# Spacing a core's indirect row transfers by small additions in place of landing waits, and spreading attention's reciprocals by chunks of rows

## The chip, the cores and the metric

One Trainium2 chip, one of its eight cores. The metric is the device time of one execution in microseconds (us); lower is better. Engines are named as in the profile: PE is TensorE, PEld its weight loads, DVE VectorE, ACT ScalarE, POOL GpSimd, SP SyncE (it only issues transfers here).

## What is computed

The reference is one layer of a hybrid network on x of shape 4 x 1024 x 256, in float32:

```python
x = x + attn_a(_layernorm(x), w_qkv, w_out, ln_scale, ln_bias)
x = x + ffn(_layernorm(x), gate_w, w1, w2, shared_w1, shared_w2)
x = x + attn_b(_layernorm(x), delta, alpha, beta, gamma)
x = x + ffn(_layernorm(x), gate_w, w1, w2, shared_w1, shared_w2)
```

`attn_a` is causal attention with 16 heads of 16 columns. Query and key are rotated, normalised per head (mean and variance over the 16 columns, then a scale and a bias), multiplied, raised to the fourth power, masked and divided by their row sum. `attn_b` is a long convolution along the batch axis of length 4 with a silu behind it. `ffn` is a mixture of 16 experts (top 6 by a softmax, inner width 176) beside a shared expert of width 352. Each token's six expert outputs are summed with the routing weights.

## The kernel before, in words

**Two parts.** `attention` writes x1, then `feed_forward` does both mixtures and the convolution between them. Both parts are written out by hand as one program for each engine, with semaphores between them.

**Attention.** The work is 4 batches x 2 halves of the heads = 8 units of 40 items (an item is a block of scores for a pair of heads). TensorE makes the scores of item n (line 697), ScalarE squares them (369), VectorE (474) or GpSimd (329) squares again, GpSimd masks the diagonal blocks (334), and TensorE multiplies by the values 8 items later (718). Between the items stand the turns of the next unit, at slots that `turns` gives. P projects, VectorE's `rotate` multiplies by cosines and sines (513, 514), C subtracts the mean (636, 637), V makes the variances (645), and R spreads their reciprocals back over the columns. The normalised q and k lie in `cs` and `sq` as four chunks c of 512 tokens: chunks 0 and 1 are q, chunks 2 and 3 are k. ScalarE's `high` (408) and VectorE's `low` (532) split them in two parts, `high` three and `low` four slots after their R. SyncE's `place` then writes q (j = 0) to DRAM and, when that has landed, reads it back in another order of partitions (273, 277), and then does the same for k (j = 1). The `rotate` of the next unit waits until all four writes of a unit have landed, because it overwrites the same tiles. Of the first unit, `place_first` copies q and k within the on-chip memory (231).

**How R works before.** `deviation` (404) leaves the roots in `rec`, 128 partitions x 128 tokens: the 32 rows 32c to 32c + 31 belong to chunk c, eight rows for each of four tiles of 128 tokens. `invert` takes the reciprocal (518) and multiplies it by `quarter`, a 0/1 table, into `apart` (520): 512 columns in which chunk c's columns are zero outside chunk c's rows. `spread_out` (654) is one product of 128 rows and 512 columns for each tile t of tokens; it gives tile t of all four chunks. So `standard` (527), `high` and `low` work on tile t of all four chunks, and q is complete only when k is: `place` waits for the fourth `low`.

**The second part.** A list of 630 items drives all engines, made by the planner `ffn_schedule` when the program is built, with costs and due times of its own (it counts 3.5 for each unit of row transfers). An item is a block of 128 rows for one expert (R, 474 of them), half a block of the shared expert (S, 128) or a gate alone (L, 28). R and S items have one silu each (1353). For item n, TensorE multiplies by the gate and up weights (1749), transposes the rows two items ahead (1717), multiplies by the down weights of item n - 3 (1778) and transposes the activations of item n - 1 (1758). ScalarE has four instructions for an R item: the silu, the copy of the transposed rows (1346), the copy of the output (1375) and the rounded activations (1360). VectorE has the product (1516, 1517) and the rest of the activations (1522), and between the items the routing, the statistics and the sums.

**Row transfers.** 16 tiles of 512 tokens (8 for each mixture) are routed in 6 groups of 3 or 2 tiles (tiles 0 to 2, 3 to 5, 6 and 7, 8 to 10, 11 to 13, 14 and 15; the text counts the groups from 0). For each tile and each of its four 128-token blocks GpSimd runs `scatter`: six indirect transfers (1312), one for each choice, put 128 rows of 1 KB where their expert's blocks lie in DRAM. When a group's blocks are done, `gather` (1328) brings six rows for each token back, and VectorE sums them (1622). Six such transfers are called a unit in what follows; there are 64 of each kind. The kernel waits for landing before each unit: a scatter until all earlier ones of its group have landed, a gather until the gather before it has. Between units stand 24 roots (`root`, lines 1294 to 1300), four small instructions for the layer norms. GpSimd works through the list `POOL` in its written order.

## Time and profile before

| | |
|---|---|
| median of 3 runs | 2511.2 us (2502.8 to 2515.9) |
| the profiled execution | 2504.8 us |
| its span, first to last instruction | 2503.1 us |
| busy: TensorE, VectorE, ScalarE, GpSimd | 2051.7, 1375.1, 1209.4, 1110.4 us |
| mean granted TensorE clock | 0.922 |
| instructions in the span | 42895 |

Attention takes about the first 700 us of the span, the second part the rest. Busy time leaves out register, branch, semaphore and transfer-issuing instructions of all engines but GpSimd, whose indirect transfers are shown as instructions (DMA_INDIRECT). "Idle before" is the time in which the engine had nothing running before an instruction, and the name behind the arrow is what came last; "issue" means that nothing visible was late, "remote" that the releaser is not in the trace.

### The profile page before, as it was taken

The numbers are of one execution on the slowest core, as the hardware profiler recorded it, in microseconds if no ns is written. First come the engines' busy times: TensorE is split into PE (matmuls) and PEld (weight loads), VectorE is DVE, ScalarE is ACT, GpSimd is POOL, SyncE is SP. The second block draws the span as 40 slices with busy tenths as digits, with TensorE's granted clock in tenths as the row PEclk, the third lists the DMA queues.
The fourth block names the chain that finished last, engine by engine and source line by source line (L and its number), as shares of the span: only waits on it lengthen the run. The fifth ranks groups of instructions, "written<-read, shape, count | busy, mean of one in ns | idle before, by whom it ended". The sixth has DMA issues, their size and how long they took to land.

```text
span 2503.1 us, 42895 instructions
## 1 busy us (share of the span) xinstructions
PE 2051.7 (82%) x11606; PEld 1388.6 (55%) x11606; DVE 1375.1 (55%) x3818; ACT 1209.4 (48%) x3024; POOL 1110.4 (44%) x1284
## 2 busy tenths in 40 slices
PE   5868887987768887899889987888985667898896
PEld 3324433433256654677567765666764555676674
DVE  3747776878756542243577532566753342555545
ACT  2645665766644433455356533454543333454442
POOL 1434453455715666501540166365346465315424
PEclk8888998999869988999999998999998789999998
DMA  4187668654155444434554355455543545546523
GB/s 111 31 220 162 137 180 216 141 93 94 25 163 158 154 160 162 161 121 134 158 161 135 108 173 162 139 176 161 161 154 126 161 150 176 169 144 186 158 91 101
DMA packets 262460, 361.39 MB, mean 144 GB/s; under 512 B 51552, under 2 KB 226976, under 8 KB 261536
## 3 DMA queue, kind: packets, MB, share of 16 engines
q1 hardware_dynamic: 224608, 256.36, 36.7%
q0 software_dynamic: 36864, 100.71, 12.1%
q10 hardware_dynamic: 768, 1.57, 0.5%
q8 instruction: 115, 1.88, 0.3%
q14 instruction: 105, 0.86, 0.1%
HBM read 209.34 MB, written 180.22 MB: 156 GB/s over the span
## 4 chain that ended last, share of the span: by engine, by line
PE 50%; issue 6%; another core or an unknown queue 5%; POOL 3%; ACT 3%; DVE 3%; DMA 2%; DVEq 0%; ACTq 0%; POOLq 0%; SPq 0%
PE ffn_psum L1749 26%; PE ffn_psum L1778 12%; PE ffn_psum L1717 5%; PE ffn_psum L1758 5%; POOL rows L1328 2%; POOL xs L1312 1%; ACT xt L1346 1%; DMA rows<-ys,idx 1%; DMA xs<-xn,idx 1%; PE ffn_psum L1730 0%; ACT sg L1353 0%; PE ffn_psum L1794 0%; DVE al L1522 0%; ACT ah L1360 0%
## 5 line engine op out<-in xcount | busy, mean ns | idle before, releaser
L1749 PE MATMUL ffn_psum<-w,xt 128*128 (+1 forms) x2152 | 776.8, 486 | 22.8 <-issue 21.7
L1328 POOL DMA_INDIRECT rows<-ys,idx x384 | 376.9, 981 | 521.5 <-DMA ys<-yo 235.2
L1522 DVE TENSOR_TENSOR al<-ffn_psum,ah 128x256 fp32r<-128x256 f32 x602 | 254.5, 423 | 470.5 <-ACT ah L1360 354.3
L1778 PE MATMUL ffn_psum<-wd,ah 128*128 (+1 forms) x1806 | 461.3, 324 | 29.2 <-DVE al L1522 22.8
L1749 PEld LDWEIGHTS ffn_psum<-w,xt 128*128 128x128 f32 x2152 | 384.2, 199 | 173.3 <-issue 66.2
L1353 ACT ACTIVATE sg<-ffn_psum 128x176 f32<-128x176 f32 x602 | 193.9, 322 | 467.6 <-PE ffn_psum L1749 336.1
L1312 POOL DMA_INDIRECT xs<-xn,idx x288 | 281.2, 976 | 232.7 <-DVE idx L1570 80.8
L474 DVE TENSOR_TENSOR a<-a 128x1024 f32<-128x1024 f32 (+2 forms) x304 | 326.8, 1101 | 91.7 <-ACT a L369 91.5
L1717 PE MATMUL ffn_psum<-f_ident,xin 128*128 128x128 f32 x948 | 193.7, 288 | 191.8 <-ACT xt L1346 120.4
L369 ACT ACTIVATE a<-attn_psum 128x1024 f32<-128x1024 f32 (+1 forms) x320 | 290.2, 942 | 121.7 <-PE attn_psum L697 121.1
L1778 PEld LDWEIGHTS ffn_psum<-wd,ah 128*128 128x128 f32 x1806 | 313.2, 197 | 51.2 <-DVE al L1522 30.3
L1375 ACT ACTIVATE yo<-ffn_psum 128x256 f32<-128x256 f32 x522 | 201.9, 387 | 256.1 <-PE ffn_psum L1778 155.9
L1717 PEld LDWEIGHTS ffn_psum<-f_ident,xin 128*128 128x128 f32 x948 | 131.5, 147 | 348.7 <-ACT xt L1346 158.7
L1778 PE MATMUL ffn_psum<-wd,al 128*128 (+1 forms) x1204 | 322.0, 288 | 0.0
L1516 DVE TENSOR_TENSOR ac<-sg,ffn_psum 128x64 f32<-128x64 f32 x602 | 130.4, 217 | 340.7 <-ACT sg L1353 209.3
L1360 ACT ACTIVATE ah<-ffn_psum 128x256 fp32r<-128x256 f32 x602 | 232.1, 386 | 115.5 <-remote 54.1
L1346 ACT ACTIVATE xt<-ffn_psum 128x256 f32<-128x256 f32 x566 | 221.6, 391 | 111.0 <-PE ffn_psum L1717 57.7
L334 POOL TENSOR_SCALAR_AFFINE_SELECT a<-a 128x256 f32<-128x256 f32 x256 | 183.6, 732 | 152.9 <-DVE a L474 143.5
L1758 PE MATMUL ffn_psum<-f_ident,ac 128*128 128x128 f32 x1204 | 235.5, 278 | 9.1 <-DVE ac L1517 8.5
L1778 PEld LDWEIGHTS ffn_psum<-wd,al 128*128 128x128 f32 x1204 | 236.1, 196 | 0.0
L329 POOL TENSOR_TENSOR a<-a 128x256 f32<-128x256 f32 x128 | 115.0, 898 | 202.4 <-ACT a L369 202.3
L1517 DVE TENSOR_TENSOR ac<-sg,ffn_psum 128x176 f32<-128x176 f32 x602 | 198.8, 330 | 0.7 <-issue 0.5
(193 smaller groups left out, 2370.9 us busy)
## 6 DMA issues: line engine op xcount, KB each, us to landing
xin<-xs SPq DMA_DIRECT2D x474, 128.0 KB
ys<-yo SPq DMA_DIRECT2D x474, 128.0 KB
acc<-x SPq DMA_DIRECT2D x24, 512.0 KB
qt<-by_head SPq DMA_DIRECT2D x42, 256.0 KB, 8.4
kt<-by_head SPq DMA_DIRECT2D x42, 256.0 KB, 8.5
xs<-x SPq DMA_DIRECT2D x3, 2944.0 KB, 20.5
by_head<-sq SPq DMA_DIRECT2D x14, 512.0 KB, 8.1
by_head<-cs SPq DMA_DIRECT2D x14, 512.0 KB, 8.8
```

What stands on the lines that cost most here:

```text
L369: act.activation(a[:, n % RA, :, 0:width(u)], S(n)[:, :, 0:width(u)], ACT.Square).then_inc(s_q1, 1)
L474: dve.tensor_tensor(t, t, t, ALU.mult).then_inc(s_a, 1)
L1312: pool.indirect_dma_start(xs[g % 3][0:NBK[g] * P, :], bass.IndirectOffsetOnAxis(at, 0), xn(q)[:, b, :], None).then_inc(s_sc[g], 16)
L1328: pool.indirect_dma_start(rowset(q, b)[:, k, :], None, ys[g % 3][0:NBK[g] * P, :], bass.IndirectOffsetOnAxis(at, 0)).then_inc(s_rows[j % 4 ...
L1346: act.activation(xt[:, i % 3], XT, ACT.Copy).then_inc(s["x"], 1)
L1360: act.activation(ah[:, f % 2], AT(f), ACT.Copy).then_inc(s["ah"], 1)
L1375: act.activation(yo[:, m % NY], Y(m), ACT.Copy).then_inc(s["y"], 1)
L1522: dve.tensor_tensor(al[:, f % 2], AT(f), ah[:, f % 2].bitcast(F32), ALU.subtract).then_inc(s["al"], 1)
L1717: last = pe.transpose(XT[:, k * P:(k + 1) * P], of[:, k * P:(k + 1) * P], ident[:])
L1749: last = pe.matmul(GU(n)[:, 0:wide], x[:, k * P:(k + 1) * P], of(k), start=k == 0, stop=k == KE - 1)
L1758: last = pe.transpose(AT(f)[:, at:at + P], ac[:, f % 2, lo:lo + P], ident[:])
L1778: last = pe.matmul(Y(m), a[:, part * P:part * P + P], of(i), start=opens and j == 0, stop=closes(n) and j == len(terms) - 1, skip_group_ch ...
```

## The change

The landing waits of `scatter` and `gather` go. Behind each of their 768 transfers stands `space`: GpSimd adds the 128 x 128 tile `ident` to itself into a tile that nobody reads, after waiting for the `space` before the last transfer. `ident` is waited for once at the start. In attention, `invert` is the reciprocal alone; R works by chunk c in place of tile t: `spread_out` makes four products of 32 rows and 128 columns, one for each tile, on the 32 rows of chunk c. `standard`, `high` and `low` work on one whole chunk, and `place` waits for the second `low` of a unit before q and for the fourth before k. The order of all engines' lists stays. What else differs is the shape of the constants.

```diff
@@ -95,13 +95,11 @@
-
-        rec, apart = t_odd[:, 0, 0:P], t_odd[:, 1, :]
+        rec = t_odd[:, 0, 0:P]
         centre, turned = consts[:, 2 * N:2 * N + P], consts[:, 2 * N + P:2 * N + 2 * P]
-        spread = consts[:, 2 * N + 2 * P + G * 32:2 * N + 2 * P + G * 32 + G * P].rearrange("p (i m) -> p i m", i=G)
-        quarter = consts[:, 2 * N + 2 * P + G * 32 + G * P:]
+        spread = consts[:, 2 * N + 2 * P + G * 32:].rearrange("p (i m) -> p i m", i=G)
...
@@ -261,7 +258,7 @@
 
             def place(w, j):
 
-                sp.wait_ge(s_lo, 4 * w + 4)
+                sp.wait_ge(s_lo, 4 * w + 2 * j + 2)
                 if w >= 2:
                     sp.wait_ge(s_s, ITEMS * (w - 1))
                 high = sq[:, 2 * j:2 * j + 2, :].rearrange("p c n -> p (c n)")
...
@@ -290,7 +287,7 @@
                     for y in range(2, 4):
                         residual_in(b - 1, y)
                 if unit < 0:
-                    sp.wait_ge(s_lo, 4)
+                    sp.wait_ge(s_lo, 2)
                     place_first(sp, 0)
                 elif unit < NU - 1:
                     for j in range(2):
...
@@ -403,10 +400,9 @@
                 act.wait_ge(s_t, n + 1)
                 act.activation(rec, T(n)[:, 0:P], ACT.Sqrt, bias=head_eps[:]).then_inc(s_ta, 1)
 
-            def high(unit, t):
-                act.wait_ge(s_td, N_TD[TURN[unit, "R", t] + 1])
-                act.activation(sq[:, :, t * P:(t + 1) * P].bitcast(F32R), cs[:, :, t * P:(t + 1) * P], ACT.Identity,
-                               bias=affine[:, 1:2]).then_inc(s_hi, 1)
+            def high(unit, c):
+                act.wait_ge(s_td, N_TD[TURN[unit, "R", c] + 1])
+                act.activation(sq[:, c, :].bitcast(F32R), cs[:, c, :], ACT.Identity, bias=affine[:, 1:2]).then_inc(s_hi, 1)
 
             def values_in(unit, i):
                 n = TURN[unit, "VV", i]
...
@@ -515,22 +511,17 @@
 
             def invert(unit):
                 dve.wait_ge(s_ta, N_TA[TURN[unit, "V", 0] + 1])
-                dve.reciprocal(rec, rec).then_inc(s_inv, 1)
-                dve.wait_ge(s_inv, unit + 2)
-                dve.tensor_tensor(apart.rearrange("p (c n) -> p c n", c=4), rec.unsqueeze(1).to_broadcast([P, 4, P]),
-                                  quarter.unsqueeze(2).to_broadcast([P, 4, P]), ALU.mult).then_inc(s_r, 1)
-
-            def standard(unit, t):
-                n = TURN[unit, "R", t]
+                dve.reciprocal(rec, rec).then_inc(s_r, 1)
+
+            def standard(unit, c):
+                n = TURN[unit, "R", c]
                 dve.wait_ge(s_t, n + 1)
-                of = cs[:, :, t * P:(t + 1) * P]
-                dve.tensor_tensor(of, of, T(n).rearrange("p (c n) -> p c n", c=4), ALU.mult).then_inc(s_td, 1)
-
-            def low(unit, t):
-                dve.wait_ge(s_hi, 4 * (unit + 1) + t + 1)
-                of = cs[:, :, t * P:(t + 1) * P]
-                dve.scalar_tensor_tensor(out=of.bitcast(F32R), in0=of, scalar=affine[:, 1:2],
-                                         in1=sq[:, :, t * P:(t + 1) * P], op0=ALU.add, op1=ALU.subtract).then_inc(s_lo, 1)
+                dve.tensor_tensor(cs[:, c, :], cs[:, c, :], T(n), ALU.mult).then_inc(s_td, 1)
+
+            def low(unit, c):
+                dve.wait_ge(s_hi, 4 * (unit + 1) + c + 1)
+                dve.scalar_tensor_tensor(out=cs[:, c, :].bitcast(F32R), in0=cs[:, c, :], scalar=affine[:, 1:2],
+                                         in1=sq[:, c, :], op0=ALU.add, op1=ALU.subtract).then_inc(s_lo, 1)
 
             def residual(unit, y):
                 b = unit // 2 - 1
...
@@ -646,12 +637,14 @@
                                          start=t == 0, stop=t == G - 1, skip_group_check=True)
                 last.then_inc(s_t, 1)
 
-            def spread_out(unit, t):
-
-                n = TURN[unit, "R", t]
+            def spread_out(unit, c):
+                n = TURN[unit, "R", c]
                 pe.wait_ge(s_r, unit + 2)
                 bank_free(n)
-                pe.matmul(T(n), spread[:, t, :], apart, start=True, stop=True).then_inc(s_t, 1)
+                for t in range(G):
+                    last = pe.matmul(T(n)[:, t * P:(t + 1) * P], spread[32 * c:32 * c + 32, t, :], rec[32 * c:32 * c + 32, :],
+                                     start=True, stop=True)
+                last.then_inc(s_t, 1)
 
             def project_values(unit, i):
                 n = TURN[unit, "VV", i]
...
@@ -1286,6 +1280,7 @@
                                channel_multiplier=-1).then_inc(s["made"], 1)
             pool.memset(zero[:], 0.0).then_inc(s["zero"], 1)
             pool.wait_ge(s["zero"], 1)
+            pool.wait_ge(s["const"], 16)
 
             def root(which, q):
                 k = ROOT[which, q]
...
@@ -1299,18 +1294,26 @@
                 pool.wait_ge(s["minus"], k + 1)
                 pool.tensor_tensor(minus, minus, r, ALU.mult).then_inc(s["root"], 1)
 
+            spaces = [0]
+
+            def space():
+
+                spaces[0] += 1
+                if spaces[0] > 1:
+                    pool.wait_ge(s["space"], spaces[0] - 1)
+                pool.tensor_tensor(spaced[:], ident[:], ident[:], ALU.add).then_inc(s["space"], 1)
+
             def scatter(q, b):
                 g = GROUP[q]
                 if b == 0 and q == GROUPS[g][0]:
                     pool.wait_ge(s["idx"], g + 1)
                     if g >= 3:
                         pool.wait_ge(s["t"], XIX(LAST[g - 3]) + 1)
-                if local(q, b):
-                    pool.wait_ge(s_sc[g], 16 * TOPK * local(q, b))
                 for k in range(TOPK):
                     at = idx[:, g % 3, local(q, b), k:k + 1]
                     pool.indirect_dma_start(xs[g % 3][0:NBK[g] * P, :], bass.IndirectOffsetOnAxis(at, 0), xn(q)[:, b, :],
                                             None).then_inc(s_sc[g], 16)
+                    space()
 
             def gather(q, b):
                 g, j = GROUP[q], B * q + b
...
@@ -1321,12 +1324,11 @@
                             pool.wait_ge(s_sc[i], SCATTERED[i])
                 if j >= 4:
                     pool.wait_ge(s["sum1"], j - 3)
-                if j:
-                    pool.wait_ge(s_rows[(j - 1) % 4], 16 * TOPK * ((j - 1) // 4 + 1))
                 for k in range(TOPK):
                     at = idx[:, g % 3, local(q, b), k:k + 1]
                     pool.indirect_dma_start(rowset(q, b)[:, k, :], None, ys[g % 3][0:NBK[g] * P, :],
                                             bass.IndirectOffsetOnAxis(at, 0)).then_inc(s_rows[j % 4], 16)
+                    space()
 
             for what, i, j in POOL:
                 if what == "root":
```

## Rows read from the trace of the kernel before

**Rows 1.** The page: busy times, and the chain that ended last, by engine.
```profile
PE 2051.7 (82%) x11606; PEld 1388.6 (55%) x11606; DVE 1375.1 (55%) x3818; ACT 1209.4 (48%) x3024; POOL 1110.4 (44%) x1284
...
PE 50%; issue 6%; another core or an unknown queue 5%; POOL 3%; ACT 3%; DVE 3%; DMA 2%; DVEq 0%; ACTq 0%; POOLq 0%; SPq 0%
```

**Rows 2.** Groups of ScalarE: count | busy us, mean ns | idle before, releasers.
```profile
L1375 ACT ACTIVATE yo<-ffn_psum 128x256 f32<-128x256 f32 x522 | 201.9, 387 | 256.1 <-PE ffn_psum L1778 155.9 <-remote 75.0 <-issue 17.9
L1353 ACT ACTIVATE sg<-ffn_psum 128x176 f32<-128x176 f32 x602 | 193.9, 322 | 467.6 <-PE ffn_psum L1749 336.1 <-issue 81.4 <-remote 47.3
```

**Rows 3.** Stretches, line 1353 alone: length, ScalarE busy (count), clock, DMA share, GB/s.
```profile
1060.00:1160.00 100.00, 14.31 (x46) 1.00 0.39 119
...
1837.00:1956.00 119.00, 8.06 (x25) 0.81 0.37 133
...
758.00:1055.00 297.00, 31.06 (x96) 0.93 0.48 160
...
sum 1200.00, ACT 126.30; mean ACT 18.04
```

**Rows 4.** Stretches, all engines: PE, PEld, DVE, ACT, POOL busy (count), clock, DMA.
```profile
979.00:993.00 14.00, 7.55 (x30) 5.19 (x30) 1.78 (x6) 1.97 (x6) 9.60 (x10) 0.75 0.45 158
...
1254.90:1262.80 7.90, 7.72 (x34) 5.41 (x33) 7.01 (x15) 4.28 (x14) 5.68 (x5) 0.78 0.59 176
...
1181.10:1188.00 6.90, 6.90 (x30) 4.69 (x29) 1.15 (x4) 1.36 (x4) 4.48 (x5) 0.79 0.67 189
...
1060.00:1160.00 100.00, 100.00 (x590) 78.73 (x589) 40.30 (x136) 56.98 (x182) 0.00 (x0) 1.00 0.39 119
...
2477.10:2485.10 8.00, 5.08 (x29) 4.00 (x29) 4.22 (x13) 2.13 (x7) 5.64 (x5) 1.00 0.52 162
```

**Rows 5.** GpSimd in order of time: start, us, instruction [idle before <-releaser].
```profile
801.53 1.04 POOL L1312 DMA_INDIRECT xs<-xn,idx  x1 [0.16 <-issue]
...
810.57 0.96 POOL L1312 DMA_INDIRECT xs<-xn,idx  x1 [1.67 <-DMA xs<-xn,idx]
...
815.63 0.96 POOL L1312 DMA_INDIRECT xs<-xn,idx  x1 [0.30 <-issue]
816.90 0.96 POOL L1312 DMA_INDIRECT xs<-xn,idx  x1 [0.30 <-issue]
817.87 0.22 POOL L1294 TENSOR_TENSOR f_rstd<-f_mv,f_eps 128x4 f32<-128x4 f32 x1
```

**Rows 6.** Line 329 alone: ns min/median/max, first and last start.
```profile
L329 POOL TENSOR_TENSOR a<-a x128: 606/722/1679, 64.4 to 681.0; 128x256 f32<-128x256 f32 x128
```

**Rows 7.** GpSimd's waits: us in total, times, longest us.
```profile
POOL rows L1328 <- DMA rows<-ys,idx: 114.0, 42, 4.7
...
POOL xs L1312 <- DMA xs<-xn,idx: 79.3, 41, 5.6
...
POOL xs L1312 <- DMA xs<-rows,idx: 25.7, 14, 3.7
```

**Rows 8.** SyncE's queue in order of time, one unit of attention.
```profile
518.51 0.34 SPq L273 DMA_DIRECT2D by_head<-sq  x1
...
522.46 2.66 SPq L277 DMA_DIRECT2D qt<-by_head  x6
525.23 0.36 SPq L273 DMA_DIRECT2D by_head<-sq  x1
...
539.49 2.66 SPq L277 DMA_DIRECT2D kt<-by_head  x6
```

**Rows 9.** TensorE's waits: us in total, times, longest us.
```profile
PE attn_psum L636 <- DVE sq L514: 41.5, 7, 13.4
...
PE attn_psum L697 <- DMA kt<-by_head: 13.8, 2, 12.5
```

**Rows 10.** VectorE in order of time: the second `low` of the same unit.
```profile
511.21 0.75 DVE L532 SCALAR_TENSOR_TENSOR cs<-cs,affine,sq 128x512 fp32r<-128x512 f32 x1
```

**Rows 11.** Line 654 alone: ns min/median/max, first and last start.
```profile
L654 PEld LDWEIGHTS attn_psum<-t_odd,rope_sb x64: 186/189/337, 39.6 to 583.4; 128*128 128x128 f32 x64
L654 PE MATMUL attn_psum<-t_odd,rope_sb x64: 592/596/1220, 39.6 to 583.9; 128*128 128x512 f32 x64
```

8 lines of the change are left out of this document (4 added, 4 removed).

## The prediction

> **What bounds the kernel now.** I read the page first, then ScalarE's waits, then tables by stretch, then single instructions. The page shows TensorE busy for 82% of the span and half of the chain that ended last. The chain also spends 6% on "issue" and 5% on "another core or an unknown queue" [rows 1]. On a program with one core that second name can only mean a wait the profile cannot place. ScalarE's groups carry the same two names, in the table as "issue" and "remote": 128.7 us before its silus and 92.9 us before its output copies [rows 2]. So the question is when ScalarE stands still although nothing visible is late.
>
> The second part runs one list of 630 items, and 602 of them have exactly one silu (line 1353). Counting silus in a stretch therefore counts items. With no row transfer on GpSimd, 46 items pass in 100 us, 2.17 us each. In the seven stretches in which GpSimd issues row transfers, 1200 us together, the silus take 126.30 us; at 322 ns each [rows 2, 3] that is 392 items, 3.06 us each. An item costs 0.89 us more whenever row transfers run, 349 us in all.
>
> The table of engines shows the form of this loss. In a quiet stretch ScalarE starts 1.8 instructions a microsecond (182 in 100 us). In an ordinary unit of six transfers it starts 4 in 6.9 us. Where two units follow each other without a landing wait (a change of group skips it; there are five such places) it starts 6 in 14 us, which at four to an item is 9.3 us an item. In seven units of 128 some transfer was longer than usual, so that six starts took 6.9 us or more in place of 6.3. There ScalarE started 75 instructions in 54.8 us; the first and the last of the seven are shown, 14 in 7.9 us and 7 in 8.0 us [rows 4]. A stretch of only 10 to 20% in the pitch more than doubled ScalarE's rate. That speaks for something that fills up at the present pitch and not at a slightly longer one. VectorE was busier than usual in these seven, so the evidence is not clean.
>
> GpSimd's own rhythm: transfers start 1.27 us apart (1.25 to 1.27 over the trace), and the next unit starts after a landing wait of 1.67 us. An arithmetic instruction starts right behind a transfer, and the transfer behind it starts 0.16 us after its end and lasts 1.04 us [rows 5].
>
> **The change, part by part.** *The spacer.* Each of 768 transfers gets an addition of 128 columns. No such addition is in the trace. Below it lies the one of 4 columns, 0.19 to 0.22 us [rows 5], above it the product of 256 columns, 0.606 us at least and 0.722 in the median [rows 6]. By columns between the two least values it is 0.40 us. The pitch becomes 1.04 + 0.40 + 0.16 = 1.60 us; with the short one it is 1.4, with the median of the long one 1.9. Its semaphore wait names the addition before the last transfer, long done: nothing. The addition of `ident` needs a constant that lands in the first microseconds of this part: nothing, as GpSimd's first root waits for VectorE anyway.
>
> The product's median stands 0.12 us above its least, beside a busy VectorE [rows 6]. The Trainium skill (SBUF — State Buffer, Who interferes with whom) says that a VectorE instruction with two SBUF inputs and a GpSimd instruction that reads SBUF lock each other out, which speaks against an addition in this place. By that rule some of the 384 weighted sums of gathered rows would wait for an addition or hold one up.
>
> I keep 0.40 us and leave the 0.12 to the range.
>
> *The landing waits.* A scatter's unit now takes five pitches of 1.26, a last transfer of 0.96 and a wait of 1.9 us (105.0 us in 55), 9.2 us; a gather's 5 x 1.25 + 0.95 + 2.7 (114.0 us in 42) = 9.9 us [rows 7]. Both become 6 x 1.60 = 9.6 us. In the seven stretches, 52 scatter units lose 0.4 us each (+21) and 64 gather units win 0.3 (-19). The root between units (four small instructions, 1.6 us) was hidden in a landing wait and no longer is, some ten times: +16. Together the seven stretches grow from 1200 to about 1215 us.
>
> *What ScalarE makes of it.* The pace in these stretches lies between the quiet 2.17 and the worst, 9.3 us [rows 3, 4]. The nearest rows are the seven stretched units: 1.37 instructions a microsecond at four to an item is 2.9 us, at a mean pitch of about 1.4. At 1.60 every transfer has slack, so I take 2.7. Then 1215 us hold 450 items where 392 passed, and 58 items less remain at 2.17 us: -126, with the longer stretches -111 us.
>
> *Where GpSimd is the bound.* Between 1837 and 1956 us only 25 items pass [rows 3]: the blocks of group 4 wait for its twelve scatter units. Here a faster ScalarE gives nothing, and the units cost 12 x 0.4 and one root, +6 us. The last 80 us are eight gathers in a row behind the last blocks: -2.
>
> *Attention, the placing of q and k.* Now SyncE writes q out only after the fourth `low`; in the unit shown q is written at 518.51, read back at 522.46, k written at 525.23, and only at 539.49 has k landed [rows 8]. VectorE may not overwrite these tiles before, in `rotate`. TensorE waits 41.5 us behind it, and once 12.5 us for k itself [rows 9]. The new order works by chunks, so q is complete after the second `low`, which ended at 511.96 [rows 10], 6.5 us before the write. In the other units the distance is 6.1 to 7.9 us. The two later `low`s keep their places, so k's write stands behind the same 14 us of q's traffic, only earlier. The removed multiplication of 512 columns costs about what `low` does, 0.75 us [rows 10], once a unit. So all ends some 7 us sooner. Of the 41.5 us, 3.5 belong to the first unit and 6.4 of the longest wait (13.4) stay: -31. The 12.5 shrink by 7. The queue past which this moves is SyncE's alone; nothing else stands in it there.
>
> *Attention, TensorE.* A spread was one product of 512 columns in two passes, 0.6 us each, with two weight loads of 0.19 us [rows 11]. It becomes four of 128 columns on 32 rows: the same columns, but eight loads. The bounds are 0 (loads hidden) and 6 x 0.19 = +1.1 us (none hidden). I take +0.3, as loads mostly run beside products (the page has them at 55% beside TensorE's 82%) [rows 1]: 32 x 0.3 = +10 us. VectorE's and ScalarE's work by chunk has the same elements as by token tile: nothing.
>
> **Sum**: -111 + 6 - 2 - 31 - 7 + 10 = -135 us, from 2504.8 us of the profiled execution (span 2503.1) to 2370. That execution lies 6.4 us under the median of the three runs, so I say 2376.
>
> **Rivals.** *Rests, not pitch* (0.17). What ScalarE lives on may be the landing pause: the trains of twelve, which have no pause inside, are the worst places. An unbroken train at 1.60 would then be one long bad place: 21% of the time (0.33 of 1.60 us) at the quiet pace, the rest at 9.3 us an item, 5.5 us together. 1215 us would hold 221 items, 171 more remain at 2.17 us: +371 +15 +6 -2 -28, 2870 us. It decides from a pace above 3.2 us an item, where the loss eats attention's gain. For it: the trains of twelve. Against it: the seven stretched units [rows 4].
>
> *Attention alone* (0.18). ScalarE's standstill has another cause than the transfers' pitch, or the loss goes with their number. The pace stays 3.06: 1215 us hold 5 items more, -11 +15, and with +6 -2 and attention's -28 the sum is -20: 2491, or 2475 to 2505 with the bounds of the spacer and the loads. The Trainium skill (SBUF — State Buffer, Who interferes with whom) has ScalarE never waiting on anyone and no contention between DMA and a compute engine. By that rule this is the outcome; the tables of [rows 3] speak against it.
>
> *Full relief* (0.10). The pace falls to 2.3: 528 items, 136 fewer to do later, -295 +15. But then GpSimd's 128 x 9.6 = 1229 us become the bound in more places; with a quarter lost to that it is -210 and -24: 2277.
>
> *The change does nothing that shows* (0.05). Additions stretch under VectorE's load to eat what ScalarE wins, and k's write stays behind other traffic: 2505 to 2515.
>
> **How the numbers follow.** The forecast has 0.50, for 2376, with 2320 to 2440 as its own range from a pace of 2.4 to 3.0. About 0.5% is what a measurement of this kernel tells from no change. Faster: 0.50 + 0.10 + 0.13 of attention alone (its 2491 is 0.8% under the median) = 0.73. Within: 0.05 + 0.05 = 0.10. Slower: 0.17. The range of 2300 to 2560 leaves out most of the full relief and most of the slower rival, some 0.2.
>
> **What would show it.** Right: in the profile after, the additions last about 0.4 us and transfers start 1.6 us apart; silus in stretches with transfers come every 2.7 us; the 221 us that silus and output copies stand under the two unplaced names halve; TensorE's 41.5 us behind `rotate` fall to about 10; the stall before group 4 grows a little. Wrong: additions beyond 0.7 us; ScalarE idle before most instructions through whole groups; q written no sooner after the second `low`; weight loads of the spread that TensorE waits for.

## The result, and the profile after

The changed kernel takes 2265.5 us in the median of nine runs (2258.9 to 2283.0), the kernel before 2510.6 us in ten: a ratio of 0.9034 (0.9011 to 0.9057), 245 us less. That is below the range given (2300 to 2560) and 110 us under the forecast. The profiled execution took 2263.2 us, its span is 2261.4.

The page of the changed kernel, busy times and the chain that ended last; against [rows 1] the unplaced 5% is gone, and GpSimd heads the chain:

```profile
PE 1994.6 (88%) x11798; PEld 1394.5 (62%) x11798; DVE 1419.9 (63%) x3810; ACT 1220.8 (54%) x3024; POOL 1456.6 (64%) x2052
...
POOL 34%; PE 27%; issue 5%; DVE 2%; DMA 1%; ACT 1%; SPq 0%; POOLq 0%; ACTq 0%; DVEq 0%
```

Silus in stretches (line 1355 of this kernel; length, ScalarE busy and count, clock, DMA share, GB/s). The row from 1180 to 1287 has no row transfers; the sum is that of the eight stretches with transfers, without the scatters before group 4 and the last eight gathers:

```profile
718.00:1031.00 313.00, 43.35 (x137) 0.99 0.56 186
1056.00:1180.00 124.00, 16.12 (x51) 0.99 0.62 187
1288.00:1403.00 115.00, 15.87 (x50) 1.00 0.59 197
1180.00:1287.00 107.00, 14.86 (x47) 1.00 0.37 115
...
1403.00:1611.00 208.00, 23.68 (x75) 0.93 0.60 183
...
sum 1064.00, ACT 135.51; mean ACT 16.94
```

In the first scatters 137 items pass in 313 us, 2.28 us each, where the kernel before took 3.09 [rows 3]. That is TensorE's own pace: the stretch without transfers has 2.28 too, with VectorE's routing in it. In all eight it is 429 items, 2.48 us each; the same transfers took 1083 us before, in eleven pieces:

```profile
sum 1083.00, ACT 111.59; mean ACT 10.14
```

These are 344 items (3.15 us each). So 85 more items pass in 19 us less: 85 x 2.17 + 19 = 203 us. The second part, from the first scatter to the end, shrank from 1744.8 to 1543.2 us (the spans less the first scatter's start): 202. The first scatter tells attention's share (line of the scatter: ns min/median/max, first and last start), 758.3 us before, now 40.1 us earlier:

```profile
L1314 POOL DMA_INDIRECT xs<-xn,idx x288: 985/986/1897, 718.2 to 1909.2; - x144
```

GpSimd in order of time, answering to [rows 5], and all additions (line 1304):

```profile
803.21 0.99 POOL L1314 DMA_INDIRECT xs<-xn,idx  x1 [0.17 <-issue]
804.23 0.41 POOL L1304 TENSOR_TENSOR spaced<-f_ident 128x128 f32<-128x128 f32 x1
804.81 0.98 POOL L1314 DMA_INDIRECT xs<-xn,idx  x1 [0.17 <-issue]
...
L1304 POOL TENSOR_TENSOR spaced<-f_ident x768: 403/408/1197, 719.5 to 2251.9; 128x128 f32<-128x128 f32 x192
```

Addition 0.41, pitch 1.60 us here. Waits (us in total, times, longest us):

```profile
ACT sg L1355 <- issue: 109.1, 132, 3.6
...
PE ffn_psum L1719 <- DMA xin<-xs: 54.8, 1, 54.8
...
ACT yo L1377 <- issue: 49.5, 186, 2.4
...
DVE sq L509 <- DMA by_head<-cs: 15.6, 3, 7.1
...
PE attn_psum L690 <- DMA kt<-sq: 11.9, 1, 11.9
...
PE attn_psum L627 <- DVE sq L510: 9.2, 3, 4.1
...
PE attn_psum L690 <- DMA kt<-by_head: 1.9, 1, 1.9
```

"Remote" has gone from ScalarE's waits; "issue" has grown beside TensorE that is 98% busy (308.5 of 314 us in the first scatters), and costs nothing there. In attention, SyncE's queue and the second `low` (line 523) of one unit, answering to [rows 8, 10]:

```profile
481.33 0.74 DVE L523 SCALAR_TENSOR_TENSOR cs<-cs,affine,sq 128x512 fp32r<-128x512 f32 x1
```

```profile
482.10 0.34 SPq L270 DMA_DIRECT2D by_head<-sq  x1
...
486.05 2.67 SPq L274 DMA_DIRECT2D qt<-by_head  x6
488.83 0.36 SPq L270 DMA_DIRECT2D by_head<-sq  x1
...
504.80 2.66 SPq L274 DMA_DIRECT2D kt<-by_head  x6
```

q is written 0.03 us after the second `low` has ended, where 6.5 us lay between. k is written 6.7 us behind q, as before, and read back 16.0 us behind that, where it had been 14.3.

### The profile page after: what moved, and what is told of

It is laid out like the page before. It is cut to its first block, busy times and chain, and to the rows that moved or that the text cites. A ratio compares the mean times of both kernels' runs of the same rounds, so it can differ in the third digit from the quotient of the medians.

```text
span 2261.4 us, 43979 instructions
## 1 busy us (share of the span) xinstructions
PE 1994.6 (88%) x11798; PEld 1394.5 (62%) x11798; DVE 1419.9 (63%) x3810; ACT 1220.8 (54%) x3024; POOL 1456.6 (64%) x2052
## 3 DMA queue, kind: packets, MB, share of 16 engines
q1 hardware_dynamic: 224608, 256.35, 40.1%
q10 hardware_dynamic: 768, 1.57, 0.4%
## 4 chain that ended last, share of the span: by engine, by line
POOL 34%; PE 27%; issue 5%; DVE 2%; DMA 1%; ACT 1%; SPq 0%; POOLq 0%; ACTq 0%; DVEq 0%
POOL rows L1329 15%; PE ffn_psum L1751 14%; POOL spaced L1304 10%; POOL xs L1314 8%; PE ffn_psum L1780 7%; PE ffn_psum L1760 2%; PE ffn_psum L1719 2%; DMA rows<-ys,idx 0%; POOL f_rstd L1292 0%; DMA ys<-yo 0%; PE ffn_psum L1732 0%; PE ffn_psum L1796 0%; PE ffn_psum L1794 0%; DMA acc<-x 0%; DVE al L1524 0%
## 5 line engine op out<-in xcount | busy, mean ns | idle before, releaser
L1751 PE MATMUL ffn_psum<-w,xt 128*128 (+1 forms) x2152 | 746.6, 470 | 10.9 <-issue 10.4
L1780 PE MATMUL ffn_psum<-wd,ah 128*128 (+1 forms) x1806 | 450.4, 318 | 63.6 <-DVE al L1524 60.9
L1751 PEld LDWEIGHTS ffn_psum<-w,xt 128*128 128x128 f32 x2152 | 373.6, 194 | 141.7 <-issue 30.7
L1314 POOL DMA_INDIRECT xs<-xn,idx x288 | 288.6, 1002 | 128.6 <-DVE idx L1572 81.5
L1780 PEld LDWEIGHTS ffn_psum<-wd,ah 128*128 128x128 f32 x1806 | 304.2, 192 | 89.1 <-issue 58.9
L1304 POOL TENSOR_TENSOR spaced<-f_ident 128x128 f32<-128x128 f32 x768 | 332.8, 433 | 18.3
L1780 PE MATMUL ffn_psum<-wd,al 128*128 (+1 forms) x1204 | 315.4, 283 | 0.0
L326 POOL TENSOR_TENSOR a<-a 128x256 f32<-128x256 f32 x128 | 120.2, 939 | 192.3 <-ACT a L366 192.3
L1719 PE MATMUL ffn_psum<-f_ident,xin 128*128 128x128 f32 x948 | 183.9, 276 | 66.1 <-DMA xin<-xs 54.8
L1780 PEld LDWEIGHTS ffn_psum<-wd,al 128*128 128x128 f32 x1204 | 229.6, 191 | 0.0
```

The lines of the kernel that those rows point to most:

```text
L1304: pool.tensor_tensor(spaced[:], ident[:], ident[:], ALU.add).then_inc(s["space"], 1)
L1314: pool.indirect_dma_start(xs[g % 3][0:NBK[g] * P, :], bass.IndirectOffsetOnAxis(at, 0), xn(q)[:, b, :], None).then_inc(s_sc[g], 16)
L1719: last = pe.transpose(XT[:, k * P:(k + 1) * P], of[:, k * P:(k + 1) * P], ident[:])
L1751: last = pe.matmul(GU(n)[:, 0:wide], x[:, k * P:(k + 1) * P], of(k), start=k == 0, stop=k == KE - 1)
L1780: last = pe.matmul(Y(m), a[:, part * P:part * P + P], of(i), start=opens and j == 0, stop=closes(n) and j == len(terms) - 1, skip_group_ch ...
```

## Experiments: which part of the change, and which half of the second

The runs met several chips, of two kinds: on those of `e5` to `e8`, `s1` to `s3` and `m1` the kernel before takes 2510 to 2516 us, on those of `e1` to `e4`, `p1` to `p4`, `m2` and `m3` 2549 to 2571. Below, these are the quicker and the slower chips. Ratios are to the kernel before on the same chip.

**Each part alone.** `e1` has the spaced transfers and the old attention, `e2` the new attention and the old transfers.

> Spaced transfers without landing waits, attention as before. Theory pitch (ScalarE is held up when row transfers start 1.27 us apart and is free at 1.6): the second part takes as long as in the changed kernel, and only attention's 40 us (first scatter at 758 in place of 718 us) are missing, so 2305 us (2290 to 2325). Rival attention (half or more of the 245 us comes from attention's new order, by a better start of all that follows): 2390 us or more.

> Attention by chunks of 32 rows, row transfers as before. Theory pitch: only attention's 40 us are won, 2470 us (2455 to 2485), and ScalarE is held in the transfer stretches as before, about 3 us an item. Rival attention: 2390 us or less.

Measured 2306.5 us and 2512.2 us, beside 2555.1: ratios 0.903 (0.899 to 0.907) and 0.986 (0.980 to 0.992). The first fits to 2 us. `e2` lies above its range, but that range was set for a quicker chip: it is 43 us under the kernel before beside it, where 40 were expected. `e1`'s second part takes 1547.5 us, and `p2` below, also on a slower chip, has 1543.2, just as the changed kernel on a quicker one; `e2`'s takes 1783.5 us against 1744.8. So what differs between the two kinds is mainly the loss beside unspaced transfers, and kernels that are fully spaced compare across them.

**Neither wait nor addition; both.**

```diff
-                    space()
```

> The landing waits stay away and the additions go too, so that nothing parts one transfer from the next. Theory pitch: all units look like the trains of twelve of the kernel before. 128 units of 7.6 us make 975 us of transfers; at 9.3 us an item they hold 105 items where 392 passed in 1200 us; 287 items at 2.17 us more, 225 us less of stretches and 40 us of attention give 2870 us (above 2600 in any case). Rival landing waits (it is their removal that frees ScalarE and GpSimd; the additions only cost): 2200 to 2260 us, faster than the changed kernel.

```diff
+                if local(q, b):
+                    pool.wait_ge(s_sc[g], 16 * TOPK * local(q, b))
...
+                if j:
+                    pool.wait_ge(s_rows[(j - 1) % 4], 16 * TOPK * ((j - 1) // 4 + 1))
```

> The additions stay and the landing waits come back. Theory pitch: ScalarE stays free in the transfer stretches, 2.3 us an item; a unit grows from 9.5 to some 10.5 to 11 us, 130 to 190 us for 128 units, of which about half shows, as GpSimd heads a third of the chain: 2355 us (2300 to 2420). Rival landing waits: back near the kernel before less attention's 40 us, 2450 us or more, with ScalarE at 3 us an item.

Without both: 2856.5 us, ratio 1.118 (1.112 to 1.123). The forecast of 2870 was met to 0.5%, in part by luck, as its price of 9.3 us an item is that of the one window in [rows 4]. In all five trains of twelve of the kernel before, 74.5 us together, ScalarE starts 58 instructions, which is 5.1 us an item. Here the trains grow longer, and the longest runs at 18.2. A train of 72 scatters in it, silus first, then all engines in the same train (PE, PEld, DVE, ACT, POOL):

```profile
860.00:951.00 91.00, 1.55 (x5) 0.58 0.32 120
```

```profile
862.00:882.00 20.00, 10.16 (x44) 6.62 (x42) 2.94 (x12) 6.87 (x15) 15.12 (x17) 0.82 0.38 139
882.00:902.00 20.00, 5.37 (x13) 3.06 (x13) 4.18 (x12) 1.09 (x3) 15.12 (x17) 0.50 0.24 99
902.00:922.00 20.00, 1.43 (x5) 1.14 (x5) 0.42 (x1) 0.77 (x2) 15.25 (x16) 0.50 0.40 141
```

TensorE itself stands in this train, and nothing that the profile shows is late:

```profile
918.05 0.79 PE L1778 MATMUL ffn_psum<-wd,ah 128*128 128x256 f32 x2 [16.88 <-issue]
```

Five items in 91 us, and TensorE's granted clock falls to its lower level (0.50 is 1.2 GHz) as TensorE stands. With both: 2456.9 us, ratio 0.962. The first scatters keep 2.32 us an item (154 in 358 us), so the landing wait takes nothing from the relief; but it makes the stretches of transfers 1466 us long in place of 1254. Of the 190 us by which the span is longer, 182 lie behind the first scatter. The time lies where the rival had it (2450 or more), the pace does not (3 us an item), so the rival falls too. The expectation that half of the longer units would show was wrong: a unit takes 11.4 us, longer than expected, and with TensorE at its own pace GpSimd is the bound nearly throughout. So both halves are needed: the additions free the other engines, and going without the landing wait pays for them.

**How wide, and where.** The same additions with other widths (`e5`, `e6`, `p3`, `e7`; in `e7` each row is read twice), on one partition (`e8`), of 256 columns behind every second transfer (`p1`), and four of 128 behind the sixth and none elsewhere (`s2`). The added lines are those of `e5`, `e6`, `p3`, `e7` (two), `e8`, `p1` (which has `e7`'s addition) and `s2`, in this order; the `.then_inc` behind each addition is left out:

```diff
-                pool.tensor_tensor(spaced[:], ident[:], ident[:], ALU.add)
+                pool.tensor_tensor(spaced[:, 0:4], ident[:, 0:4], ident[:, 0:4], ALU.add)
+                pool.tensor_tensor(spaced[:, 0:64], ident[:, 0:64], ident[:, 0:64], ALU.add)
+                pool.tensor_tensor(spaced[:, 0:96], ident[:, 0:96], ident[:, 0:96], ALU.add)
+                twice = ident[:].unsqueeze(1).to_broadcast([P, 2, P])
+                pool.tensor_tensor(spaced[:].rearrange("p (t n) -> p t n", t=2), twice, twice, ALU.add)
+                pool.tensor_tensor(spaced[0:1, :], ident[0:1, :], ident[0:1, :], ALU.add)
...
+                if k % 2 == 0:
+                    return
...
-                    space()
+                for _ in range(4):
+                    space()
```

> Each addition has 4 columns in place of 128: some 0.2 us, a pitch of 1.40 us, units of 8.4 us, 145 us less of GpSimd in all. Theory low threshold (any gap ahead of a transfer frees ScalarE): about half of the 145 us shows, 2190 us (2150 to 2230). Rival gradual (what the seven stretched units of the kernel before showed at a mean pitch of 1.4, 2.9 us an item): 1075 us of transfers hold 371 items where 1256 us held 481; 110 more at 2.17 and 181 us less of stretches give 2320 us (2280 to 2500).

> Each addition has 64 columns: some 0.3 us, a pitch of 1.48 us, units of 8.9 us, 80 us less of GpSimd. Theory low threshold: 2225 us (2200 to 2250). Rival gradual: ScalarE takes 2.5 to 2.6 us an item in the transfer stretches and eats the 80 us, 2265 us or more.

> Each addition has 96 columns: 0.355 us, pitch 1.54, 38 us less of GpSimd than with 128. Between 64 columns (2399 us) and 128 (2265 us). If the pace follows the gap as above, 0.51 us gives 2.4 starts a transfer, 2.6 us an item where TensorE and GpSimd want 2.3 to 2.7: 2285 us (2255 to 2320). Rival threshold (128 is far above what is needed): 2245 us.

> Each addition has 256 columns (the 128 twice): some 0.63 us, a pitch of 1.83, units of 11 us. Both theories have ScalarE quite free, 2.3 us an item or less; GpSimd takes 190 us more and heads the chain. A unit of 11 us is what the kernel with additions and landing waits had, so 2430 us (2400 to 2480). If ScalarE were still held a little at 1.6, this would show as shorter stretches per item than 2.28 in the first scatters.

> Each addition works on one partition of 128 columns: it lasts as long (0.40 us) but moves a 128th of the data. Theory time (only the pitch counts): 2265 us (2250 to 2280). Rival load (an addition of 128 partitions, by its reads and writes of the on-chip memory, holds back something that would disturb ScalarE): ScalarE is held again, 2350 us or more.

> An addition of 256 columns (0.62 us) behind every second transfer, none behind the others: pitches of 1.27 and 1.83 us in turn, 1.55 in the mean, near the 1.59 of the changed kernel. Theory gap (ScalarE gets through in proportion to the time that a gap exceeds 0.3 us, and may use it later: gaps of 0.30, 0.36, 0.46 and 0.56 us gave it 0.3, 1.1, 2.0 and 2.8 or more starts a transfer in the first scatters): a pair gives over 5 starts, as two spaced transfers do, 2265 us (2240 to 2300). Rival every transfer (a transfer right behind another holds ScalarE whatever follows): 2400 us or more.

> No addition between the six transfers of a unit, four additions behind the last: a unit of about 7.6 + 1.9 = 9.5 us, as in the changed kernel, with the gap in one piece. Theory place (what a gap gives can be used only shortly after; this is the kernel before with an addition in place of the landing wait): about 3.1 us an item in the transfer stretches, 2450 us (2400 to 2500). Rival mean (only the mean pitch counts, as the pairs came out like the 96 columns): 2265 to 2300 us.

The pitch is that of the 72 scatters of the second routed group in a row (their length by 72); us an item in the first scatters, `e3`'s in its long train:

| kernel | addition us | pitch us | us an item | median us | ratio (95%) |
|---|---|---|---|---|---|
| `e3`, none | - | 1.27 | 18.2 | 2856.5 | 1.118 (1.112 to 1.123) |
| `e5`, 4 columns | 0.207 | 1.41 | 5.5 | 2717.4 | 1.082 (1.078 to 1.086) |
| `e6`, 64 | 0.301 | 1.49 | 2.9 | 2399.5 | 0.957 (0.952 to 0.962) |
| `p3`, 96 | 0.354 | 1.54 | 2.6 | 2340.6 | 0.913 (0.909 to 0.918) |
| `e8`, 128 on one partition | 0.388 | 1.57 | 2.26 | 2257.5 | 0.899 (0.896 to 0.903) |
| changed kernel, 128 | 0.408 | 1.59 | 2.28 | 2265.5 | 0.903 (0.901 to 0.906) |
| `e7`, 256 | 0.623 | 1.81 | 2.34 | 2413.2 | 0.960 (0.956 to 0.962) |
| `p1`, 256 in every second gap | 0.62 | 1.55 | 2.7 | 2338.6 | 0.913 (0.909 to 0.916) |
| `s2`, four at the end | 4 x 0.40 | 1.54 | 2.9 | 2437.9 | 0.972 (0.968 to 0.976) |

(`p1`'s pitch is the mean of 1.27 and 1.83.) Two rows behind the table, silus in the first scatters of `e5` and of `s2`:

```profile
716.00:930.00 214.00, 12.32 (x39) 0.72 0.36 126
...
717.50:1023.70 306.20, 33.90 (x105) 0.96 0.49 163
```

Both expectations of `e5` fell: not 2190 nor 2320 but 2717. `e6` and `p3` came out slower than expected too (2.9 us an item for 2.5 to 2.6; 2341 us for 2285), `p1` between its two theories (2339 us, for 2265 or above 2400); `e7`, `e8` and `s2` lie in their ranges. Time falls steeply up to a pitch of 1.57 and rises beyond it with GpSimd's own length. `e3`, `p3` and `p1` ran on slower chips, where held stretches cost more; that is worth 45 us in the kernel before, so the 75 us between `p3` and the changed kernel are not the chip's alone. A 128th of the data gives the same relief, so it is the time of the addition that counts and not what it moves. `p1`, at the mean pitch of `p3`, gives its time: a bare pair does no more harm than its mean pitch, if the gap behind it is long. Over six transfers that no longer holds: `s2` has the mean pitch of its neighbours, but its first scatters run at 2.9 us an item, close to the kernel before, and its second part is only 31 us shorter than there. The gap in one piece is what a landing wait had given.

With the addition on one partition, VectorE's busy time falls as well:

```profile
PE 1989.2 (88%) x11798; PEld 1390.1 (62%) x11798; DVE 1394.8 (62%) x3810; ACT 1219.9 (54%) x3024; POOL 1445.1 (64%) x2052
```

That is 25.1 us under the changed kernel for the same VectorE instructions. The change is in the sums of gathered rows, whose inputs lie in on-chip memory; without additions (`e3`), with those of one partition (`e8`) and with those of 128 (the changed kernel), a sum takes 478, 527 and 575 ns:

```profile
L1622 DVE SCALAR_TENSOR_TENSOR ysh_sb<-rows,wt,ysh_sb 128x256 f32<-128x256 f32 x144 | 68.8, 478 | 0.0
...
L1624 DVE SCALAR_TENSOR_TENSOR ysh_sb<-rows,wt,ysh_sb 128x256 f32<-128x256 f32 x144 | 75.9, 527 | 0.0
...
L1624 DVE SCALAR_TENSOR_TENSOR ysh_sb<-rows,wt,ysh_sb 128x256 f32<-128x256 f32 x144 | 82.8, 575 | 0.0
```

By the lock rule of the Trainium skill (SBUF — State Buffer, Who interferes with whom), which the prediction weighed, an addition that reads SBUF and a VectorE instruction with two SBUF inputs hold each other up; the sums agree. By the same rule the lock is held for the whole instruction, so one partition for 0.388 us should cost nearly as much as 128 for 0.408; it costs half, and why stays open. The second part takes 1529.2 us in `e8` and 1543.2 in the changed kernel. The shorter additions alone would give that (768 x 0.02 = 15 us of GpSimd), so what VectorE's part in it is these runs do not tell.

**Bytes or issue.** `p4` is `e3` with scatters that carry a quarter of each row.

```diff
-                    pool.indirect_dma_start(xs[g % 3][0:NBK[g] * P, :], bass.IndirectOffsetOnAxis(at, 0), xn(q)[:, b, :],
+                    pool.indirect_dma_start(xs[g % 3][0:NBK[g] * P, :].rearrange("r (f n) -> (r f) n", f=4), bass.IndirectOffsetOnAxis(at, 0), xn(q)[:, b, 0:64],
```

> No additions and no landing waits, and the scatters carry only 64 of the 256 columns of each row (the rows land packed in the first quarter of the group's slots, so the experts' inputs are not the reference's); gathers stay whole. Theory issue (what GpSimd does to send off a transfer holds ScalarE): scatter trains as without additions before, over 10 us an item in the long ones, 2850 us (2800 to 2880). Rival bytes (the moved rows hold it): the scatter trains run at 2.3 us an item and only gathers are slow, 2550 us or less.

2860.5 us in two runs, ratio 1.116. Silus in the same train:

```profile
869.00:961.00 92.00, 1.57 (x5) 0.60 0.14 43
```

Still five items, at 43 in place of 120 GB/s. So for scatters the moved bytes don't matter (gathers stayed whole); what is left is the sending off of a transfer, or the number of its pieces, which is the same.

**Attention.** `p2` is the changed kernel with q waiting for the fourth `low` again.

```diff
-                sp.wait_ge(s_lo, 4 * w + 2 * j + 2)
+                sp.wait_ge(s_lo, 4 * w + 4)
...
-                    sp.wait_ge(s_lo, 2)
+                    sp.wait_ge(s_lo, 4)
```

> The changed kernel, but q waits for the fourth low again. Theory of the prediction (the earlier write of q brings 38 us, the eight weight loads of a spread in place of two cost up to 10): 2300 us (2290 to 2315). Rival work (attention's 40 us come from the multiplication and the weight loads that went, not from q's write): 2265 to 2275 us.

2325.2 us, ratio 0.908, above the range of both theories: q's earlier write brings more than expected. The first scatters of `e1`, `e2` and `p2`, all three on slower chips:

```profile
L1321 POOL DMA_INDIRECT xs<-xn,idx x288: 986/988/1519, 760.4 to 1953.4; - x144
```

```profile
L1305 POOL DMA_INDIRECT xs<-xn,idx x288: 955/963/2012, 722.5 to 2094.4; - x144
```

```profile
L1314 POOL DMA_INDIRECT xs<-xn,idx x288: 985/986/1787, 776.2 to 1965.3; - x144
```

The work by chunks costs attention 776.2 - 760.4 = 15.8 us, and q's earlier write brings 776.2 - 722.5 = 53.7 (58.0 against the changed kernel's 718.2, on another chip; one profile each).

## Experiments: which engine is held

Up to here the text, like the prediction, speaks of a ScalarE that is held. Three kernels measure that by themselves. They compute none of the layer; engines copy and multiply one tile in fixed orders beside row transfers. Each ran once, and within a kernel its phases are compared with each other.

> A kernel that computes none of the layer (it copies x to the output). In eight phases ScalarE and VectorE each run 60 copies of 128x256, at first without any semaphore between them (no transfers; 24 scatters of one row tile back to back; 24 with an addition of 128 columns behind each), then each copy of one waits for the other's last (the same three), then TensorE and VectorE in turn beside 24 bare scatters, then ScalarE copying from the on-chip memory in place of the accumulators beside 24 bare scatters. Theory instructions (ScalarE itself is held, whatever it waits for): in the second and the last phase ScalarE starts fewer than 10 copies in the 30 us of the train, VectorE runs its 60 untouched, the turns of TensorE and VectorE are untouched, and in the third phase ScalarE is free. Rival messages (the semaphore signals between engines are late): ScalarE runs free in the second phase, and all turns are slow beside a bare train, TensorE's too.

In `m1` both theories fell: no phase was held. Free copies ran at full speed beside the bare train (39 of ScalarE and 32 of VectorE in 10 us), and turns between the two were as quick beside bare transfers as beside spaced ones, 12 in 10 us. TensorE and VectorE in turn, with one product a turn, took 0.99 us a turn beside the train and behind it. All engines, free copies, bare turns, spaced turns:

```profile
24.90:34.90 10.00, 0.19 (x1) 0.00 (x0) 10.00 (x32) 10.00 (x39) 7.79 (x8) 1.00 0.26 92
149.00:159.00 10.00, 0.28 (x1) 0.00 (x0) 4.89 (x12) 4.29 (x12) 7.73 (x8) 1.00 0.26 92
201.70:211.70 10.00, 0.24 (x1) 0.00 (x0) 4.84 (x12) 4.34 (x12) 8.84 (x13) 1.00 0.22 80
```

> A kernel that computes none of the layer. Eleven phases; in each TensorE transposes a tile, ScalarE copies it, VectorE copies the copy, 40 times round (in phase 7 all run free), beside 24 row transfers. Phase 0: all extras, no row transfers. 1: all extras (second wait on ScalarE's copies, a plain load by SyncE every second round, three more products a round), bare train. 2: the same with additions. 3: no extras, bare train. 4, 5, 6: the second wait alone, SyncE's loads alone, the products alone, bare train. 7: free copies with own semaphore waits. 8: all extras beside gathers. 9: targets of a transfer 24 rows apart. 10: silu in place of the copy. Theory ingredients (one of these together with a bare train holds ScalarE): phase 1 is slow, under 10 rounds in the 30 us of the train, phases 0 and 2 are not, and among 3 to 6 the one with the culprit is slow too. Rival whole program (it takes something that m2 does not have, such as a long stream of instructions that must be fetched): all phases take as long a round as phase 0 does with the same extras.

In `m2` a ring of TensorE, ScalarE and VectorE took 1.3 us a round without transfers. Beside 24 bare scatters (30 us) it made 12 rounds with all extras, 24 with additions (37.5 us), 19 without extras, 17 with second waits alone, 11 with TensorE's products alone, and 11 with all extras and targets 24 rows apart. So the products are the ingredient that counts most; second waits are not. SyncE's loads alone left 22 rounds and silu in place of the copy 19, but in these two phases GpSimd itself stood still once for 3 us or more, so the train was not bare throughout.

> A kernel that computes none of the layer. Eleven phases of 40 rounds beside trains of 40 row transfers (51 us bare, 64 us with additions); P is TensorE (two transposes, then three more products), A ScalarE's copy, D VectorE's copy. 0: P-A-D, no train. 1: P-A-D, bare scatters. 2: the same with additions. 3: bare, without the three products. 4: P-D. 5: P-A. 6: P-D-A (VectorE waits for TensorE, ScalarE for VectorE). 7: A-D with TensorE streaming beside it. 8, 9, 10: P-D, P-A, P-D-A beside bare gathers. Theory TensorE's signal (it is late whoever waits for it): 4, 5, 6 and 8 to 10 are all held, under 20 rounds in 50 us, 7 is free, and in 6 it is VectorE that starts late. Theory ScalarE (what reaches or starts it is late): 4 and 8 are free (40 rounds within 50 us), 5 and 9 held, and in 6, 7 and 10 it is ScalarE that starts late behind VectorE. Rival three in a ring (only a long ring is held): 4, 5, 7, 8, 9 free. In each case 0 and 2 are free.

Rounds in the first 50.6 us of each bare train in `m3` (the eleven phases' copies, counted by line; phase 0 has 39 in 49.3 us without transfers): P-A-D 14, P-D 14, P-A 15, P-D-A 16, P-A-D without the three products 23; beside gathers P-D 14, P-A 23, P-D-A 12. With additions P-A-D makes 32 in 51 us: one for each transfer, 1.59 us a round where it is 1.24 without transfers, so this ring is relieved and not quite free. P-A beside gathers misses the theory's "under 20". Its train is not bare throughout: GpSimd idles once for some 3 us in the middle, and TensorE then runs on; 12 of the 23 rounds lie ahead of that pause and 11 behind it. The trains of P-D-A and of the ring without products have such a pause too, so their counts are a little high. VectorE is held like ScalarE if it is the one that waits for TensorE, and A-D, where nobody does, is free. Phase 6 (P-D-A) in order of time:

```profile
485.89 0.47 PE L124 MATMUL ps<-ident_sb,row 128*128 128x128 f32 x1 [5.01 <-ACT a_out L100]
...
486.16 0.42 PE L125 MATMUL ps<-ident_sb,row 128*128 128x128 f32 x1
...
486.38 0.84 PE L127 MATMUL ps<-ident_sb,row 128*128 128x128 f32 x3
494.77 0.42 DVE L111 COPY d_out<-ps 128x256 f32<-128x256 f32 x1 [9.38 <-remote]
495.23 0.42 ACT L100 ACTIVATE a_out<-d_out 128x256 f32<-128x256 f32 x1 [9.39 <-issue]
```

VectorE waits for TensorE alone and may start when the second product (line 125) is done; by the record that is at 486.6 us, and it starts at 494.8. ScalarE follows VectorE by 0.46 us, and TensorE follows ScalarE by 0.47. So "remote" can only be TensorE here. Phase 7 goes further: TensorE has 200 products with no wait and no signal among them, beside A-D:

```profile
557.30:567.30 10.00, 9.56 (x70) 9.41 (x70) 4.32 (x12) 4.82 (x13) 7.68 (x8) 0.81 0.26 93
567.30:577.30 10.00, 1.98 (x7) 1.05 (x7) 4.30 (x12) 4.94 (x12) 7.68 (x8) 0.71 0.29 105
577.30:587.30 10.00, 1.49 (x4) 0.61 (x4) 4.22 (x13) 4.99 (x12) 7.62 (x8) 0.50 0.30 107
...
608.50:628.40 19.90, 16.45 (x113) 15.29 (x113) 0.00 (x0) 0.00 (x0) 0.10 (x1) 0.73 0.00 0
```

After 70 products in the first 10 us, 7 and 4 follow in the next two, while ScalarE and VectorE go on with 12 or 13 each; when the train has ended TensorE makes 113 in 20 us. The clock does not explain this: at its lower level, 0.50, a product takes 0.37 us, as the rows below show. The products in between start 1.4, 2.1 or 2.8 us apart, most of them 2.8:

```profile
575.79 0.37 PE L127 MATMUL ps<-ident_sb,row 128*128 128x128 f32 x1 [1.06 <-issue]
578.59 0.37 PE L127 MATMUL ps<-ident_sb,row 128*128 128x128 f32 x1 [2.43 <-issue]
580.71 0.37 PE L127 MATMUL ps<-ident_sb,row 128*128 128x128 f32 x1 [1.76 <-issue]
583.54 0.37 PE L127 MATMUL ps<-ident_sb,row 128*128 128x128 f32 x1 [2.46 <-issue]
```

So the held engine is TensorE. ScalarE only showed it, because each of its four instructions an item waits for TensorE, whose ends in the record are modelled. In the layer itself the row of `e3` above, TensorE idle for 16.88 us with nothing late, says the same. That it still got 70 products through at first looks like a store of instructions that runs empty because it is refilled too slowly beside a bare train. This is argued and not shown, and one thing does not fit a store of fixed size: P-A-D gets some 50 products through in 12 us before it is held, and without the three extra ones only some 34 in 24 us, though a slower use should let more through. Whether instructions come late or products finish late stays open, and so does what in a bare train causes it.

**A better version.** `s1` is the changed kernel again. `s3` has the addition on one partition, 64 columns in the scatters of group 4, and none in the last two gather units.

```diff
-                pool.tensor_tensor(spaced[:], ident[:], ident[:], ALU.add).then_inc(s["space"], 1)
+                pool.tensor_tensor(spaced[0:1, 0:n], ident[0:1, 0:n], ident[0:1, 0:n], ALU.add).then_inc(s["space"], 1)
...
-                    space()
+                    space(64 if g == 4 else P)
...
-                    space()
+                    space(P if j < 4 * TT - 2 else 0)
```

> The changed kernel once more, on whatever chip the others of this call get. If the kernel before takes about 2510 us there, 2265 us. If it takes about 2555 us: 2265 us if only its held ScalarE differs between chips (then the kernel with the old attention, 2306 us, was 41 us slower than this one), 2308 us if everything is longer in proportion (then attention's part would be nothing).

> Additions on one partition (0.39 us), of 64 columns in the twelve scatter units of group 4, for which TensorE waits, and none in the last two gather units, behind which ScalarE has nothing left. 72 x 0.1 + 12 x 0.33 = 11 us less of GpSimd where it is the bound, and 8 us from the one partition: 2246 us on a chip on which the changed kernel takes 2265. Rival: the 25 items beside group 4 slow down and take it back, 2257 us or more.

On a chip on which the kernel before takes 2510.4 us, `s1` took 2265.3 us (ratio 0.9025, 0.8986 to 0.9063) and `s3` 2250.2 (0.8959, 0.8925 to 0.8993). The forecast was 2246. The two intervals just touch, so 15 us are likely and not certain. They are those of the one partition: in the profile of each, the second part takes 1544.2 us in `s1`, 1528.9 in `s3` and 1529.2 in `e8`, so of the narrower and the missing additions nothing shows, where the forecast had 11 us. `s1` met a quicker chip and so says nothing of its second question; `p2`'s second part (above) does.

## Why the prediction missed

The sum had -107 us for the second part and -28 for attention; the spans give -202 and -40.

- **Spacer and pitch** (0.40 and 1.60 us): 0.408 and 1.59. Right.
- **Landing waits** (both kinds of unit 9.6 us, stretches 15 us longer): a unit is 6 x 1.59 = 9.5 us, but the stretches came out 19 us shorter. A stretch also holds waits for items, and these come sooner: GpSimd's 66.8 us behind VectorE's sums (line 1615) are gone.
- **The pace in the stretches** (2.7 us an item): this step failed, by its size. It is 2.48, and 2.28 where neither GpSimd nor anything else is short. At 2.7 the 1064 us would have held 394 items, 50 more than before: 50 x 2.17 + 19 = 128 us, where 203 were won. The 2.7 came from seven single units of a mean pitch of about 1.4, each between units that had been held. `e5` shows what 1.4 gives when it lasts (5.5 us an item), `s2` that a pause at a unit's end counts for less, and the table that relief is complete at 1.57 to 1.59. The other end was misread too: the trains of twelve have 5.1 us an item together, not 9.3. A value between 2.17 and 9.3, taken near the nearest row, was a guess on a steep slope; "full relief" (2277, given 0.10) was the case that came.
- **What is held** (ScalarE): wrong engine. The sign that the 221 us under "issue" and "remote" would halve failed with it: "remote" went, but 158.6 us of "issue" stayed (109.1 + 49.5), harmless. The sum did not need the engine's name; the search for a cause did. [rows 4] had the right one beside it: TensorE starts 30 products in the 14 us of a train, and 590 in 100 us without transfers.
- **Group 4** (+6): its scatters take 116.9 us from first to last start, 4.5 more. Right. TensorE's one wait there grew from 33.9 to 54.8 us, as it now arrives sooner.
- **The tail** (-2): 74.3 us in place of 79.0, -5. Its eight units were counted among the 64 gather units as well.
- **Placing q and k** (-38): too small, -53.7 by `p2` and `e2`. The two terms of the sum came nearly as forecast: TensorE's waits behind `rotate` fell from 41.5 to 9.2, near the 10 forecast, and its 13.8 for k to 1.9 [rows 9]. From `p2` to the changed kernel these two waits fall by 30.0 and 13.1, that for the first unit by 2.3, and one that the sum left out by 9.3: TensorE's for VectorE's output of the attention (`ao`, 17.9 to 8.6). Together they are 54.7. Behind it stands VectorE, which had waited 49.8 us for the writes and now waits 15.6.
- **The spread** (+10, with equal product time): +15.8 for all work by chunks, within the bounds given for the loads (0 to 35), but for another reason than they. The product time is not equal, 256 products at 271 ns (69 us) in place of 64 at 596 (38 us):

```profile
L645 PEld LDWEIGHTS attn_psum<-t_odd,rope_sb x256: 181/187/332, 37.9 to 550.8; 32*128 32x128 f32 x128
L645 PE MATMUL attn_psum<-t_odd,rope_sb x256: 270/271/577, 37.9 to 551.0; 32*128 32x128 f32 x128
```

- **The rivals.** Rests, not pitch: out, the changed kernel has no rests and runs at 2.48 us an item, and `e4`, which has them, gains nothing from them. Attention alone: out by `e1`. The Trainium skill (SBUF — State Buffer, Who interferes with whom), named beside it, says that TensorE and ScalarE never wait on anyone, of their access to SBUF. For ScalarE `m1` agrees. For TensorE phase 7 of `m3` (4 products in 10 us in place of 57) shows that nothing may be concluded from it about a bare train; whether SBUF has any part in that hold no run here shows. The change does nothing that shows: out, 245 us.

## What to carry to other kernels

Where GpSimd sends indirect transfers back to back, look at TensorE's starts in such a stretch against a quiet one, whatever engine the waits name: 0.4 us of small work behind each transfer, 0.3 us more of pitch, was worth far more here than it cost. Then sweep its length on the chip, since 0.1 us too little cost 134 us here (64 columns) and 0.2 us too much 148 (256), spread it, as one long pause per six transfers leaves most of the loss, and let it work on one partition, which was 14 us better in the second part. When an engine idles on "issue" or "remote", follow the ring back: the engine that shows the gap need not be the one that is held.

## What had not been expected of the hardware

- TensorE is held beside bare row transfers at a pitch of 1.27 us: 4 products in 10 us against 57 after the train, with ScalarE and VectorE untouched. The more products a round has, the sooner it shows: in `m2` the ring made 12 rounds with the three extra ones and 19 without.
- In most phases the hold begins 8 to 24 us into the train, and one pause of GpSimd of some 3 us ends it for a few rounds.
- The held products start 1.4, 2.1 or 2.8 us apart, multiples of about 0.7 us.
- A quarter of the bytes in the scatters changes nothing, and the hold is there for scatters and gathers.
- A GpSimd addition costs VectorE's sums of rows 50 ns each when it works on one partition and 100 on all 128.
- Chips differ by 45 us in the kernel before (2510 and 2555) and by nothing that shows in the spaced second part (1543.2 us in the changed kernel and 1543.2 in `p2`).
